# Routed rows that carry both expert weights, and a schedule for their scatters

## What was changed

A row's weight for expert 1 now stands left of the row (column 1) and that for expert 2 right of it (column 258). The scatter for expert 1 sends columns 0 to 257, that for expert 2 columns 2 to 259; the column that is not sent stays zero in the table. Slot numbers are in elements instead of rows. VectorE adds the two columns once in four slots, into `wcol`, and ScalarE scales with `wcol`. Group 0's 32 scatters go in eight parts of four, each but the first behind a count of ScalarE's finished steps; group 1's go in pairs behind finished slots. The names of the two semaphores they raise are `l_s0` and `l_s1`; other uses of them follow suit.

```diff
@@ -152,7 +152,7 @@
-        wcol = sb("wcol", [P, 4])
+        wcol = sb("wcol", [P, XB])
@@ -170,7 +170,8 @@
         sb("under_rows", [P, 2 * HK], stack=s1)
-        N0 = sb("N0", [P, TILES, XW], stack=s1)
+        N0w = sb("N0", [P, TILES, XW], stack=s1)
+        N0 = N0w[:, :, X0:X0 + D]
         wq_sb, wk_sb, wv_sb = (sb(n, [P, DC, NHEAD * DH], stack=s1)[:, :, :] for n in ("wq_sb", "wk_sb", "wv_sb"))
@@ -197,7 +198,8 @@
         sb("under_slots", [P, 2 * HK + TILES * XW + 3 * DC * NHEAD * DH], stack=s2)
-        fx = [sb(f"fx{k}", [P, XW], stack=s2)[:, :] for k in range(XB)]
+        fx8 = sb("fx8", [P, XB, XW], stack=s2)
+        fx = [fx8[:, k, :] for k in range(XB)]
         fxT = [sb(f"fxT{k}", [P, DC, P], stack=s2)[:, :, :] for k in range(2)]
@@ -382,9 +384,7 @@
-                for done in ("l_sa", "l_sb"):
-                    sp.wait_ge(s[done], 8 * LT * (g + 1))
-                sp.wait_ge(s["l_sc2"], 16 * LT * (g + 1))
+                sp.wait_ge(s[f"l_s{g}"], 16 * 2 * LT)
                 if g:
@@ -442,8 +442,7 @@
-            for sent in ("l_sa", "l_sb"):
-                sp.wait_ge(s[sent], 8 * LT * LG + 16 * FREED)
+            sp.wait_ge(s["l_s1"], 16 * 2 * (LT + FREED))
             weights(3)
@@ -510,7 +509,8 @@
                 po.memset(vbd[k], 0.0)
-            po.memset(N0[:, :, D:XW], 0.0)
+            po.memset(N0w[:, :, 0:X0], 0.0)
+            po.memset(N0w[:, :, X0 + D:XW], 0.0)
             po.memset(upper[:, :], 0.0)
@@ -536,30 +536,32 @@
-            def send(k, t0, t1, done, slot0=None):
-
-                for t in range(t0, t1):
-                    if slot0 is not None and (t - t0) % BREAK == 0 and slot0 + SLOTS * ((t - t0) // BREAK) > 0:
-                        po.wait_ge(s["f_ys"], slot0 + SLOTS * ((t - t0) // BREAK))
-                    po.indirect_dma_start(
-                        XS, bass.IndirectOffsetOnAxis(ap=slot[k][:, t:t + 1], axis=0),
-                        N0[:, t, :], None).then_inc(s[done], 16)
-
             def send_rows(g):
...
                 po.wait_ge(s["rout"], g + 1)
-                half = LT // 2
-                parts = [(LT * g, "l_sa"), (LT * g + half, "l_sb")]
-                step = SLOTS * half // BREAK
-                paced = [step * i + 2 - SLOTS if g else None for i in range(4)]
-                for (t, done), at_slot in zip(parts, paced):
-                    send(0, t, t + half, done, at_slot)
-                for (t, done), at_slot in zip(parts, paced[2:]):
-                    po.wait_ge(s[done], 16 * half * (g + 1))
-                    po.tensor_copy(N0[:, t:t + half, D:D + 1], m2[:, t:t + half].rearrange("p (t a) -> p t a", a=1))
-                    po.drain()
-                    send(1, t, t + half, "l_sc2", at_slot)
+                for i in range(2 * LT):
+                    k, t = i // LT, LT * g + i % LT
+                    if g and i and i % 2 == 0:
+                        po.wait_ge(s["f_ys"], max(SLOTS * i // BREAK + 2 - SLOTS, 1))
+                    if g == 0 and i == 4:
+                        po.wait_ge(s["st_sb"], 4 * PAIRS - 10)
+                    if g == 0 and i == 8:
+                        po.wait_ge(s["st_sb"], 4 * PAIRS - 4)
+                    if g == 0 and i == 12:
+                        po.wait_ge(s["l_hs"], 1)
+                    if g == 0 and i == 16:
+                        po.wait_ge(s["l_hs"], LQ)
+                    if g == 0 and i == 20:
+                        po.wait_ge(s["l_xa"], LQ + 3)
+                    if g == 0 and i == 24:
+                        po.wait_ge(s["l_lt"], 2 * LQ)
+                    if g == 0 and i == 28:
+                        po.wait_ge(s["l_ev"], 3)
+                    part = (slice(0, X0 + D), slice(X0, XW))[k]
+                    po.indirect_dma_start(
+                        XS1, bass.IndirectOffsetOnAxis(ap=slot[k][:, t:t + 1], axis=0),
+                        N0w[:, t, part], None).then_inc(s[f"l_s{g}"], 16)
@@ -617,7 +619,7 @@
                 for t in range(t0, t1):
-                    done = ("l_sa", "l_sb")[k] if t < FREED else f"sc{k + 1}"
+                    done = "l_s1" if t < FREED else f"sc{k + 1}"
                     po.indirect_dma_start(
@@ -860,7 +862,7 @@
                     for c in range(DC):
-                        last = nc.tensor.transpose(bank[j % 2][:, c * P:c * P + P], fx[j % XB][:, c * P:c * P + P], ident[:, :])
+                        last = nc.tensor.transpose(bank[j % 2][:, c * P:c * P + P], fx[j % XB][:, X0 + c * P:X0 + c * P + P], ident[:, :])
                     last.then_inc(s["f_tp"], 1)
@@ -1245,7 +1247,9 @@
                         ac.wait_ge(s[f"ys_out{j % YB}"], 16 * (j // YB))
-                    act(fy[j % YB], bank[(7, 5)[j % 2]][:, 0:D], ACT.Copy, scale=fx[j % XB][:, D:D + 1]).then_inc(s["f_ys"], 1)
+                    if j % 4 == 0:
+                        ac.wait_ge(s["f_xt"], j + 3)
+                    act(fy[j % YB], bank[(7, 5)[j % 2]][:, 0:D], ACT.Copy, scale=wcol[:, j % XB:j % XB + 1]).then_inc(s["f_ys"], 1)
@@ -1650,7 +1654,8 @@
                 ve.drain()
-                ts(slots[:, :, t0:t0 + n], hot2[:, :, 0:n], float(base), None, ALU.add)
+                for k in range(2):
+                    ts(slots[:, k, t0:t0 + n], hot2[:, k, 0:n], float(XW), float(XW * base + X0 * k), ALU.mult, ALU.add)
                 nc.vector.tensor_copy(slots_y[:, :, t0:t0 + n], hot2[:, :, 0:n])
@@ -1682,8 +1687,8 @@
                 rsqrt(sp_r[:, :, :], sp_x[:, :, :], sp_e[:, :, :])
-                tt(N0[:, t0:t0 + n, D], sp_x[:, 0, :], sp_r[:, 0, :], ALU.mult)
-                tt(m2[:, t0:t0 + n], sp_x[:, 1, :], sp_r[:, 1, :], ALU.mult)
+                tt(N0w[:, t0:t0 + n, X0 - 1], sp_x[:, 0, :], sp_r[:, 0, :], ALU.mult)
+                tt(N0w[:, t0:t0 + n, X0 + D], sp_x[:, 1, :], sp_r[:, 1, :], ALU.mult)
                 ve.drain()
@@ -1706,6 +1711,14 @@
                     nc.vector.tensor_copy(fxT[j % 2].rearrange("p c n -> p (c n)"), bank[j % 2][:, 0:D]).then_inc(s["f_xt"], 1)
+                    if j % 4 == 1:
+                        k = j % XB - 1
+                        for i in (1, 2):
+                            ve.wait_ge(s[f"xs_in{(j + i) % XB}"], 16 * ((j + i) // XB + 1))
+                        if j > XB:
+                            ve.wait_ge(s["f_ys"], j - 5)
+                        tt(wcol[:, k:k + 4], fx8[:, k:k + 4, X0 - 1], fx8[:, k:k + 4, X0 + D], ALU.add)
+                        ve.drain()
                     i = j - LS * g - 3
...
```

More of the change, by code:

```diff
@@ L276, in build @@
             b2_in b2_hi b2_lo b2_zero sw_in rw_in
-            l_sa l_sb l_sc2 l_nr l_tp l_xa l_xd l_lg l_lt l_tn l_ev l_su l_hs l_sy l_xu
+            l_s0 l_s1 l_nr l_tp l_xa l_xd l_lg l_lt l_tn l_ev l_su l_hs l_sy l_xu
             f_tp f_xt f_h f_hs f_y f_ys
@@ L331, in memory_rows @@
                 t0, k = b * BT, S // RATE
-                sp.dma_start(N0[:, t0:t0 + 4, 0:D],
+                sp.dma_start(N0[:, t0:t0 + 4, :],
                              x[b, k:k + CONV, :].rearrange("(t p) d -> p t d", p=P)).then_inc(s[f"s_in{b}"], 16)
-                sp.dma_start(N0[:, t0 + 4:t0 + 7, 0:D],
+                sp.dma_start(N0[:, t0 + 4:t0 + 7, :],
                              x[b, CONV + S:T - S, :].rearrange("(t p) d -> p t d", p=P)).then_inc(s[f"s_in{b}"], 16)
-                sp.dma_start(N0[0:S, t0 + 7, 0:D], x[b, T - S:T, :]).then_inc(s[f"s_in{b}"], 16)
-                sp.dma_start(N0[S:P, t0 + 7, 0:D], ctx_in[b]).then_inc(s[f"s_in{b}"], 16)
+                sp.dma_start(N0[0:S, t0 + 7, :], x[b, T - S:T, :]).then_inc(s[f"s_in{b}"], 16)
+                sp.dma_start(N0[S:P, t0 + 7, :], ctx_in[b]).then_inc(s[f"s_in{b}"], 16)
             def x_rows(b):
@@ L1585, in memory_add @@
                         t, n = b * BT + i, {3: k, 7: S}.get(i, P)
-                        stt(X[0:n, t, :], N0[0:n, t, 0:D], rstd[0:n, t:t + 1], X[0:n, t, :], ALU.mult, ALU.add)
+                        stt(X[0:n, t, :], N0[0:n, t, :], rstd[0:n, t:t + 1], X[0:n, t, :], ALU.mult, ALU.add)
                     t = b * BT + BT - 1
-                    tt(X[S:P, t, :], X[S:P, t, :], N0[S:P, t, 0:D], ALU.add)
+                    tt(X[S:P, t, :], X[S:P, t, :], N0[S:P, t, :], ALU.add)
                 ve.drain()
@@ L1601, in rows_in @@
                     for t in range(QT * q, QT * q + QT):
-                        last = ts(N0[:, t, 0:D], X[:, t, :], mean[:, t:t + 1], rstd[:, t:t + 1], ALU.subtract, ALU.mult)
+                        last = ts(N0[:, t, :], X[:, t, :], mean[:, t:t + 1], rstd[:, t:t + 1], ALU.subtract, ALU.mult)
                     last.then_inc(s["l_nr"], 1)
```

## What the kernel has to compute

```python
def _L0_ffn_ref(X, routing_W, expert_bias, sW1, sb1, sW2, sb2, rW1, rb1, rW2, rb2):
    shared = jax.nn.silu(X @ sW1 + sb1) @ sW2 + sb2
    logits = jnp.einsum('btd,ed->bte', X, routing_W) + expert_bias
    activation = jnp.sqrt(jax.nn.softplus(logits))
    top_vals, top_idx = jax.lax.top_k(activation, K)               # K = 2 of E = 8 experts
    combine = jnp.sum(jax.nn.one_hot(top_idx, E, dtype=X.dtype) * top_vals[..., None], axis=-2)
    Xf = X.reshape(-1, d)                                          # 4096 rows of 256
    cf = combine.reshape(-1, E)
    hdn = jax.nn.silu(jnp.einsum('nd,edh->enh', Xf, rW1) + rb1[:, None, :])   # hidden 128
    y = jnp.einsum('enh,ehd->end', hdn, rW2) + rb2[:, None, :]
    routed = jnp.einsum('ne,end->nd', cf, y).reshape(B, T, d)
    return shared + routed
...
x = x + _L0_xattn_ref(ctx_1024, _layernorm(x, axis=-1), ...)
x = x + _L0_ffn_ref(_layernorm(x, axis=-1), ...)
x = x + _L1_xattn_ref(_layernorm(x, axis=-1), ctx_1024, ctx_1024, ...)
x = x + _L1_ffn_ref(_layernorm(x, axis=-1), ...)
```

## Baseline

| | us |
|---|---|
| median of 3 runs | 864.26 (859.72 to 871.23) |
| the profiled execution | 863.83 |
| its span in the profile | 862.0 |
| TensorE matmul busy | 776.1 (90%) |
| GpSimd busy | 429.2 (50%) |
| scatters of the first layer (L544), 64 | 65.1 busy, 99.2 idle before them |
| `fx<-xs_dram` loads, 80 of 130.0 KB | 3.7 from issue to landing |

### Profiler output for the unedited kernel

One profiled execution on the slowest core, in us unless ns is written; L12 is line 12 of the kernel. 1 busy time (PEld: TensorE's weight loads), 2 busy tenths in 40 slices (PEclk: granted clock), 3 DMA queues, 4 the chain that ended last, 5 costly groups with the idle time before them and its releaser, 6 DMA issues.

```text
span 862.0 us, 16552 instructions
## 1 busy us (share of the span) xinstructions
PE 776.1 (90%) x4538; PEld 676.3 (78%) x4538; DVE 497.7 (58%) x1345; ACT 490.5 (57%) x1374; POOL 429.2 (50%) x398
## 2 busy tenths in 40 slices
PE   2989984999899689999999999799999999999991
PEld 1645643887788568999998998688999999999991
DVE  5937854653455458888888978776222222245342
ACT  1367743565456378888777788345444444444440
POOL 2200745554786069888655678635773222222221
PEclk9799998999999789999999999799999999999997
DMA  8899994786799694283330153633443222455524
GB/s 248 287 314 317 319 310 166 226 251 224 140 238 236 226 284 92 36 209 85 91 101 2 50 190 109 197 94 109 133 130 96 72 63 75 154 169 169 167 92 164
DMA packets 122115, 143.02 MB, mean 166 GB/s; under 512 B 10391, under 2 KB 113612, under 8 KB 121004
## 3 DMA queue, kind: packets, MB, share of 16 engines
q1 hardware_dynamic: 90520, 92.03, 36.1%
q0 software_dynamic: 19856, 38.88, 16.6%
q10 hardware_dynamic: 11654, 11.05, 3.9%
HBM read 71.28 MB, written 70.65 MB: 165 GB/s over the span
## 4 chain that ended last, share of the span: by engine, by line
PE 71%; issue 7%; DVE 6%; ACT 5%; POOL 4%; DMA 4%; DVEq 1%; SPq 1%; POOLq 0%; ACTq 0%
PE psum L684 26%; PE psum L960 9%; PE psum L982 8%; PE psum L1048 6%; PE psum L1053 6%; PE psum L1049 6%; POOL xs_dram L544 3%; PE psum L1062 3%; PE psum L970 3%; ACT pr L1330 2%; PE psum L863 2%; PE psum L1030 2%; DMA X<-in_x_dram 1%; DMA fx<-xs_dram 1%; DVE wlo L2004 1%
## 5 line engine op out<-in xcount | busy, mean ns | idle before, releaser
L633 POOL DMA_INDIRECT yk_dram<-ys,L x71 | 70.2, 989 | 175.1 <-ACT ys L1402 174.0
L571 POOL DMA_INDIRECT X<-yl_dram,slots_y x64 | 101.5, 1585 | 32.9 <-issue 14.6
L1330 ACT ACTIVATE pr<-psum,nmx 128x64 f32<-128x64 f32 x512 | 108.4, 365 | 11.5 <-DVE nmx L2034 11.3
L544 POOL DMA_INDIRECT xs_dram<-N,slots x64 | 65.1, 1017 | 99.2 <-DVEq L1687 50.6
L1048 PE MATMUL psum<-whi,xTh 128*128 x284 | 110.3, 388 | 3.2 <-ACT xTh L1384 3.2
L2130 DVE TENSOR_TENSOR hs<-psum,hs 128x384 f32<-128x384 f32 x71 | 39.7, 559 | 127.1 <-PE psum L1053 118.4
L684 PE MATMUL psum<-w_sb,cz 128*128 x426 | 104.0, 380 | 1.4 <-ACT ys L1402 1.2
L1049 PE MATMUL psum<-wlo,xTh 128*128 x284 | 96.6, 340 | 0.0
L684 PEld LDWEIGHTS psum<-w_sb,cz 128*128 128x128 f32 x426 | 75.4, 190 | 9.5 <-issue 2.2
L613 POOL TENSOR_TENSOR pr<-pr,sm 128x1024 f32<-128x1024 f32 x32 | 62.5, 1952 | 26.8 <-DVE sm L2041 24.8
L621 POOL DMA_INDIRECT xs_dram<-N,slots x64 | 66.4, 1038 | 18.9 <-issue 18.1
(11 more groups left out here) (338 smaller groups left out, 1862.9 us busy)
## 6 DMA issues: line engine op xcount, KB each, us to landing
fx<-xs_dram SPq DMA_DIRECT2D x80, 130.0 KB, 3.7
xs_dram<-fill SPq DMA_DIRECT2D x4, 2600.0 KB, 15.9
yl_dram<-fy SPq DMA_DIRECT2D x80, 128.0 KB, 3.5
xs<-xs_dram SPq DMA_DIRECT2D x71, 130.0 KB, 2.1
wlo<-in_L_ffn_W_dram SPq DMA_DIRECT2D x4, 1536.0 KB, 7.1
ym<-yk_dram ACTq DMA_DIRECT2D x12, 512.0 KB, 5.1
xs_dram<-cz SPq DMA_DIRECT2D x1, 5200.0 KB, 28.0
xs_dram<-cz SPq DMA_DIRECT2D x8, 650.0 KB, 6.9
```

The lines of the kernel that those rows point to most:

```text
L544: po.indirect_dma_start(XS, bass.IndirectOffsetOnAxis(ap=slot[k][:, t:t + 1], axis=0), N0[:, t, :], None).then_inc(s[done], 16)
L571: po.indirect_dma_start(X[:, t, :], None, YL[b // 2], bass.IndirectOffsetOnAxis(ap=slot_y[k][:, t:t + 1], axis=0), compute_op=ALU.add).the ...
L633: po.indirect_dma_start(YK, bass.IndirectOffsetOnAxis(ap=yid[:, j:j + 1], axis=0), ys[j % YB], None).then_inc(s[f"y_out{j % YB}"], 16)
L1330: last = act(pr[b][:, S * h:S * h + S], bank[2 * b + h // 8][:, S * (h % 8):S * (h % 8) + S], ACT.Exp, bias=nmx[:, h:h + 1])
```

## Expected

The prediction took the first layer, where the change acts, to be bound by the first group's scatters of routed rows; 6.6 + 3.2 + 0.7 - 1.0 = 9.5 us faster gave 855 us, range 848 to 863.

## Timing with the edit

The edit cost 0.58% of the run time.

The changed kernel takes 868.21 us (median of 42 runs) against 864.01 us of the kernel before (42 runs beside it): ratio 1.0058, 95% interval 1.0042 to 1.0075, so 4.2 us slower by the medians and 5.0 us by the ratio. The profiled execution took 869.88 us, span 868.1 us (before: 863.83 and 862.0).

The account below looks back on a forecast made before the run.

Parts of the forecast that it names:

- VectorE's 20 small additions, and ScalarE's wait for them, off the chain mostly, 1 us: Routed slots: VectorE's additions of weights and ScalarE's wait for them were to cost 1 us, mostly off the chain.
- The two waits for the landing of scatters go, and TensorE starts 6.6 us earlier: First group's scatters: GpSimd's waits of 8.15 and 6.21 us vanish; TensorE starts routed slots at about 141.2, 6.6 us earlier.
- With about 2 us idle the clock holds, 3.2 us: Start of routed slots: TensorE's 7 us at granted clock 0.54 become about 3.8 us, 3.2 us less.
- Pairing the second group's scatters saves 0.7 us: Second group's scatters: sending them in pairs takes away perhaps 0.7 us of waiting for loads.
- The gain moves through to the end: Routed slots to the end: TensorE paces the slots and gathers start from their stores, so the whole 9.5 us arrives.
- The strongest way to a time that is not faster: the last scatters land some 10 us after issue, 866 us: First group's last four scatters land late behind full queues, TensorE starts at 149, clock falls: 866 us; no own chance given.

## Review

### Why the prediction was wrong

The forecast was 855 us (848 to 863), 9.5 us faster: 6.6 us for an earlier start of the routed slots, 3.2 us for the clock, 0.7 us for pairing, less 1.0 us for the additions of weights. The kernel took 868.21 us against 864.01 us, 4 to 5 us slower. In the trace the earlier start was there (6.2 us at ScalarE's first scaling), and the slots behind it, blocks of 128 routed rows, took 9.6 us longer, where 1.0 us had been allowed.

**The main cause.** In every fourth slot VectorE adds the weights of four slots at once, and for that waits for the loads of the next two slots. The load of slot j+2 is issued when ScalarE has scaled slot j-5, in one case of the trace at 153.80 us, 2.45 us before VectorE wants it (VectorE stood 0.85 us until 157.10), and it landed after 3.22 us. The loads took 3.2 us to land in the first group's slots and 4.0 us in the second's (medians). So VectorE stood 10.9 us ahead of 11 of 20 additions, and its row copies came late to TensorE (6.7 us, of which 1.3 us before the first slot, against 0.5 us before the change) and to ScalarE (11.8 us, against none). The slots of the two groups took 9.6 us longer. With the loads issued one slot earlier and nothing else altered the kernel took 859.43 us, 0.4% faster than before instead of 0.6% slower; with the wait put alone into the kernel before, that one took 870.65 us against 864.46 us. About 2.5 of the 9.6 us are not explained by that wait alone; that they come from ScalarE being held up too is only argued.

**VectorE's 20 small additions, and ScalarE's wait for them, off the chain mostly, 1 us.** This is the step that failed. It cost 7.3 to 9.4 us by the medians, the changed kernel's 868.21 us against three variants of it without the fault (858.80 to 860.90 us), and 8.7 to 9.7 us by the ratios to the kernel before. An addition itself takes about 0.15 us, and that costs little: with 80 of them, one a slot and waiting only for that slot's rows, the kernel took 860.90 us. What was not priced is what an addition waits for. It lies on VectorE's queue ahead of the next row copies, so a wait in it is a wait of the whole loop. ScalarE's wait is innocent: with it kept and the additions left out (and with them the second expert's weight), the kernel took 858.80 us.

**The two waits for the landing of scatters go, and TensorE starts 6.6 us earlier.** Right. From the first scatter to the first transposes it took 52.65 us instead of 59.63, so 7.0 us less. That it was the landing of earlier scatters that GpSimd stood for (8.15 and 6.21 us) is not shown: the profile has both idle times under `issue`, and behind the copy of the second weight (0.21 us at 109.53) that waits for this landing, not ahead of it; the eight scatters it waits for were issued by 98.05 us, and landing took 5.5 us there (median). Both idle times came with that copy, and with the copies gone the longest idle time ahead of a scatter of the first group is 2.37 us. And the next thing was close behind: VectorE was still busy with the second group's ranking until 141.7 us and stood another 1.08 us before the copy of the first slot's weights, so TensorE waited 1.31 us for the first row copy. The prediction had no VectorE on this path; in the kernel before that copy of weights was done 5.5 us ahead of the first transposes. At the first scaling 6.2 us were left.

**With about 2 us idle the clock holds, 3.2 us.** Wrong, and the second term that failed. TensorE stood 1.71 us, worked 0.79 us on the transposes, stood 1.31 us, and its granted clock was 0.51 from 144 to 146 us, the lower of its two levels (1.2 of 2.4 GHz), and back at 1.00 from 148 us on. The Trainium skill, "TensorE: Matmul & The Clock Gate", Part 1, says that the clock follows how busy the array has been recently and knows two states; the trace agrees with both, at 0.51 and 1.00. The low stretch did get shorter: by the granted clock of the stretches TensorE worked about 3.4 us of the slots at the lower level (until about 147.4 us) instead of about 5.7 us (147.85 to about 153.5 us), which by an estimate from these numbers is worth 1.1 us. No such gain shows: first transposes to first scaling took 5.60 us instead of 4.83. In the three variants without the main cause (loads seven slots ahead; each slot's own weights added in that slot; no additions) first transposes to 40th scaling took 60.5 to 61.7 us, against 60.4 us before. Their gain over the kernel before is 3.7 to 4.7 us by the ratios; the start alone came 4.8 to 7.0 us earlier in them, from first scatter to first transposes.

**Pairing the second group's scatters saves 0.7 us.** Not seen. In those three variants the first group's slots took 56.3 to 56.6 us, against 55.56 before. Pairing was not run by itself, so its own worth stays open, and so does what made these slots 0.7 to 1.0 us longer, in one profiled execution each.

**The gain moves through to the end.** Right, where the slots keep their pace: with each slot's own weights the 80th scaling came 5.0 us earlier counted from the first scatter (194.19 us against 199.23), and the profiled span was 6.1 us shorter, 0.8 us of it because the first scatter came earlier.

**The strongest way to a time that is not faster: the last scatters land some 10 us after issue, 866 us.** The measured 868.21 us is near, but by luck: the last scatter started at 137.15 us, the loads were issued from 139.61 us on, 2.46 us later, and TensorE started at 141.80 us and not at 149.

A load's landing time was not the same in a quiet and in a busy stage. The first load of routed rows took 2.16 us in the kernel before; in the slots of the changed kernel, with the DMA engines busy for 64 to 99% of a stretch, the median was 3.2 and 4.0 us. The Trainium skill, "DMA: Bandwidth & Descriptors", Latency and other measured facts, says that the access latency of device memory makes up most of a transfer's fixed cost and grows under load. The trace agrees that landing takes longer under load, by these numbers; how much of it is access latency and how much a wait in the queues no run here shows.

### What to carry to other kernels

When several small operations of a pipelined loop are gathered into one, ask what the gathered one must wait for: it needs the newest of its inputs, and stands in its engine's queue ahead of work that others need now. Compare the lead of that input, counted in steps of the loop, with its landing time in the busy stage, not with that of a quiet one; here one more slot of lead, about 1.4 us, decided between slower and faster. And a gap in TensorE's work that gets shorter does not yet keep its clock: look whether any gap is left.

### What the runs showed of the hardware that was not expected

TensorE's granted clock fell to 0.51 after gaps of 1.71 and 1.31 us with 0.79 us of transposes between them. In the kernel before it fell within a gap of 8.62 us, and with each slot's own weights added in its slot it fell too, to 0.51, after a gap of 3.92 us. A load of 130 KB from device memory landed in 2.16 us when it came first, and in 3.2 to 4.0 us (medians of the two groups) in the slots.
